# Three pairs of attention tiles, remainders in place, values at the end of the step

### What does this kernel compute?

```python
xn = modulate(layernorm(x), shift_a, scale_a)
q, k, v = heads(xn @ wq + bq), heads(xn @ wk + bk), heads(xn @ wv + bv)
scores = einsum('bhqd,bhkd->bhqk', q, k) / sqrt(hd)
out = einsum('bhqk,bhkd->bhqd', softmax(scores), v)
x = x + (merge(out) @ wo + bo)
x = x + (gelu(modulate(layernorm(x), shift_f, scale_f) @ w1 + b1) @ w2 + b2)
```

### Which lines change?

The tiles of the probabilities become three pairs deep: `p_hi` grows from four tiles to six, `p_lo` is laid over `p_full`, and the remainder is written where the exponential stood. The number of bytes stays the same. The exponential of a pair then waits for the values three pairs back, and the rounded copy waits only for its exponential. `attend` goes from the even slot, between the two kinds of scores, to the end of the odd slot that follows; the copy of a head's result goes from behind one exponential to ahead of the next one; the transfers of a head, and the reciprocals, follow one and two slots later. What the MLP's first steps wait for follows from the tiles. `POOL_KT` is empty, so GpSimd's part of the splitting has no work before or after.

```diff
--- before.py
+++ after.py
@@ -123,9 +123,11 @@
 
     TILE = T * 4
     p_place, pf_place, halves_place, attnT_place = take(8 * TILE), take(4 * TILE), take(4 * TILE), take(8 * TILE)
-    p_hi = at("p_hi", [P, 4, T], p_place)
-    p_lo = at("p_lo", [P, 4, T], p_place + 4 * TILE)
-    p_full = at("p_full", [P, 4, T], pf_place)
+    PAIRS = 3
+    assert pf_place == p_place + 8 * TILE
+    p_hi = at("p_hi", [P, 2 * PAIRS, T], p_place)
+    p_full = at("p_full", [P, 2 * PAIRS, T], p_place + 2 * PAIRS * TILE)
+    p_lo = at("p_lo", [P, 2 * PAIRS, T], p_place + 2 * PAIRS * TILE)
     u_place = take(2 * TILE)
     u_sb = at("u_sb", [VW, 2, T], u_place)
     rows = at("rows", [P, 2, T], u_place)
@@ -253,7 +255,7 @@
                        + [(32, "recip", 0, 0), (46, "recip", 0, 1), (62, "recip", 0, 2), (14, "recip", -1, 3)])
 
         ATTN_AT = [{37: (0, 0), 51: (0, 1)}, {3: (-1, 2), 18: (-1, 3), 47: (0, 0), 54: (0, 1)}]
-        RECIP_AT = {23: (0, 0), 39: (0, 1), 55: (0, 2), 7: (-1, 3)}
+        RECIP_AT = {25: (0, 0), 41: (0, 1), 57: (0, 2), 9: (-1, 3)}
 
 
         STACK_LATE = {45: [(1, 0)], 47: [(1, 1)], 48: [(1, 2)], 49: [(1, 3)], 57: [(1, 4)], 58: [(1, 5)], 60: [(1, 6)]}
@@ -313,6 +315,11 @@
 
         def splits_on_pool(n):
             return n % SUB in POOL_KT[n // 64]
+
+        def p_tiles(m):
+
+            first = 2 * ((m + 2) % PAIRS)
+            return slice(first, first + 2)
 
         def pair_split(eng, m):
 
@@ -465,7 +472,7 @@
 
                 def attend(b, live, tau):
 
-                    rel, h, kt0 = lagging(tau, 4)
+                    rel, h, kt0 = lagging(tau, 5)
                     for kt in (kt0, kt0 + 1) if rel in live else ():
                         n = 64 * (b + rel) + SUB * h + kt
                         pair_split(pe, n // 2)
@@ -479,9 +486,10 @@
                                 wait(pe, max_done, 32 * NB)
                         if kt == 0 and h % 8 == 0:
                             wait(pe, v_lo, 4 * (b + rel) + 2 + h // 4)
-                        pe.matmul(u_bank(NH * (b + rel) + h)[0:VW, :], r(v_op[:, kt, h, :]), r(p_hi[:, kt, :]),
+                        tile = p_tiles(n // 2).start + kt % 2
+                        pe.matmul(u_bank(NH * (b + rel) + h)[0:VW, :], r(v_op[:, kt, h, :]), r(p_hi[:, tile, :]),
                                   start=(kt == 0), stop=False)
-                        pe.matmul(u_bank(NH * (b + rel) + h)[0:VW, :], r(v_op[:, kt, h, :]), r(p_lo[:, kt, :]),
+                        pe.matmul(u_bank(NH * (b + rel) + h)[0:VW, :], r(v_op[:, kt, h, :]), r(p_lo[:, tile, :]),
                                   start=False, stop=(kt == TT - 1)).then_inc(av_done, 1)
 
                 def up(i, parts=range(KD)):
@@ -521,8 +529,6 @@
                             for e in range(2):
                                 pe.matmul(ST[e][:], r(stack[0:97, 1, t % RING, (s + e) * P:(s + e + 1) * P]),
                                           r(stack[0:97, 0, t % RING, :]), start=True, stop=True).then_inc(st_ready, 1)
-                        if tau % 2 == 0:
-                            attend(b, live, tau)
                         rel, h = (t + 4) // NH, (t + 4) % NH
                         if rel in live and tau % 2 == 0:
 
@@ -565,6 +571,8 @@
                             condition(1, h, k)
                         if b == -1 and tau in T_TURN_AT:
                             turn_condition(1, T_TURN_AT[tau])
+                        if tau % 2:
+                            attend(b, live, tau)
                         if b == NB - 1 and tau in UP_AT:
                             up(*UP_AT[tau])
 
@@ -611,11 +619,11 @@
 
                 for i in range(STEPS + 1):
                     if i == 0:
-                        attend(NB, {-1}, 0)
+                        attend(NB, {-1}, 1)
                     if UP_AT[63][0] < i + 1 < STEPS:
                         up(i + 1)
                     if i == 1:
-                        attend(NB, {-1}, 2)
+                        attend(NB, {-1}, 3)
                     if i:
                         down(i - 1)
                     if i == SPREAD_STEP:
@@ -728,19 +736,18 @@
                                 if f == 0:
                                     act.wait_ge(mod_done, 2)
                                 modulate_second(b + rel, f, f_bank(f))
-                        if 0 in live and tau % 2 == 0:
-
-                            m, pair = 32 * b + tau // 2, slice(tau % 4, tau % 4 + 2)
-                            wait(act, st_ready, 2 * m + 2)
-                            pair_split(act, m - 2)
-                            act.activation(p_full[:, pair, :], st_pair[:], ACT.Exp, scale=SCALE).then_inc(full_done, 1)
-                            wait(act, full_done, m + 1)
-                            wait(act, av_done, 2 * m - 2)
-                            act.activation(r(p_hi[:, pair, :]), p_full[:, pair, :], ACT.Copy).then_inc(exp_done, 1)
-                        if s == 2:
-                            rel, h = (0, t - 1) if t >= 1 else (-1, NH - 1)
+                        if s == 0:
+                            rel, h = (0, t - 2) if t >= 2 else (-1, t + NH - 2)
                             if rel in live:
                                 copy_u(b + rel, h)
+                        if 0 in live and tau % 2 == 0:
+
+                            m = 32 * b + tau // 2
+                            wait(act, st_ready, 2 * m + 2)
+                            wait(act, av_done, 2 * (m - PAIRS + 1))
+                            act.activation(p_full[:, p_tiles(m), :], st_pair[:], ACT.Exp, scale=SCALE).then_inc(full_done, 1)
+                            wait(act, full_done, m + 1)
+                            act.activation(r(p_hi[:, p_tiles(m), :]), p_full[:, p_tiles(m), :], ACT.Copy).then_inc(exp_done, 1)
                         if b == -1 and tau in T_COPY_AT:
                             copy_condition(1, T_COPY_AT[tau])
                         if b == -1 and tau in W_SPLIT_AT:
@@ -772,12 +779,12 @@
 
 
                 for i in range(STEPS):
-                    if i == 1:
-                        copy_u(NB - 1, NH - 1)
+                    if i < 2:
+                        copy_u(NB - 1, NH - 2 + i)
                     wait(act, h_ready, i + 1)
                     wait(act, hid_lo, i - 1)
                     if i < 2:
-                        pair_split(act, 32 * NB - 2)
+                        wait(act, av_done, 2 * (32 * NB - 2))
                     act.activation(hid_full[:, i % 2, :], HB[i % 2][:], ACT.Gelu,
                                    bias=vec[:, col["b1"] + i % KF:col["b1"] + i % KF + 1]).then_inc(gelu_done, 1)
                     if i in ATTN_STEP:
@@ -865,7 +872,8 @@
                     rel, h, kt = lagging(tau, 2)
                     n = 64 * (b + rel) + SUB * h + kt
                     if rel in live and tau % 2 == 0:
-                        mine = slice(kt, kt + 2 - splits_on_pool(n + 1))
+                        mine = p_tiles(n // 2)
+                        mine = slice(mine.start, mine.stop - splits_on_pool(n + 1))
                         wait(dve, exp_done, n // 2 + 1)
                         dve.tensor_tensor(r(p_lo[:, mine, :]), p_full[:, mine, :], p_hi[:, mine, :],
                                           ALU.subtract).then_inc(split_dve, 1)
@@ -993,7 +1001,7 @@
                         wait(dve, gelu_done, i + 1)
                         downs(dve, i - 1)
                         if i < 2:
-                            wait(dve, av_done, 64 * NB - 2 + 2 * i)
+                            wait(dve, av_done, 2 * (32 * NB - 2 + i))
                         dve.tensor_copy(r(hid[:, 2 * (i % 2) + HI, :]), hid_full[:, i % 2, :]).then_inc(hid_hi, 1)
                         wait(dve, hid_hi, i + 1)
                         dve.tensor_tensor(r(hid[:, 2 * (i % 2) + LO, :]), hid_full[:, i % 2, :],
@@ -1059,8 +1067,10 @@
                     rel, h, kt = lagging(tau, 1)
                     n = 64 * (b + rel) + SUB * h + kt
                     if rel in live and splits_on_pool(n):
+                        tile = p_tiles(n // 2).start + 1
                         wait(pool, exp_done, n // 2 + 1)
-                        pool.tensor_tensor(r(p_lo[:, kt, :]), p_full[:, kt, :], p_hi[:, kt, :],
+                        wait(pool, split_dve, n // 2 + 1)
+                        pool.tensor_tensor(r(p_lo[:, tile, :]), p_full[:, tile, :], p_hi[:, tile, :],
                                            ALU.subtract).then_inc(split_pool, 1)
 
                 def split_weight(n, h):
@@ -1206,7 +1216,7 @@
                             for i, parts in enumerate(STACK_PARTS):
                                 sp.dma_start(stack[HD * i:HD * (i + 1), :, h % RING, :],
                                              staging[HD * j:HD * (j + 1), parts, :]).then_inc(stack_landed[h % RING], DMA)
-                        if s == 0:
+                        if s == 1:
```

### What does the profiler show before the change?

How to read it: one execution, slowest core, us unless ns; L and a number is a source line. 1 busy time by engine, 2 the same in 40 slices (tenths; PEclk the granted TensorE clock), 3 DMA queues, 4 the chain that set the end, 5 groups by cost and what they waited for, 6 DMA issues and landing times.

```text
span 471.2 us, 7164 instructions; the slowest of 8 cores (463.7 to 471.2 us)
## 1 busy us (share of the span) xinstructions
PE 434.9 (92%) x1926; PEld 320.6 (68%) x1926; DVE 311.4 (66%) x408; ACT 248.3 (53%) x328; POOL 82.5 (18%) x81
## 2 busy tenths in 40 slices
PE   5876899999899988999997779999998999999997
PEld 5255156677577755877763547888886888888885
DVE  2351469989998886779889985654538764334423
ACT  0443038789887876678678983522222533333310
POOL 5258000131020202402021101050094000000000
PEclk9889699999999999899999999999999999999999
DMA  7799253253406165341604132732112335332102
GB/s 191 257 203 266 67 124 106 51 126 81 103 15 140 43 128 132 87 96 31 135 20 124 46 86 83 225 115 70 66 46 89 105 119 185 110 110 89 46 0 89
DMA packets 28533, 49.52 MB, mean 105 GB/s; under 512 B 6608, under 2 KB 6736, under 8 KB 28496
## 3 DMA queue, kind: packets, MB, share of 16 engines
q1 hardware_dynamic: 28496, 49.08, 39.0%
HBM read 29.92 MB, written 2.10 MB: 68 GB/s over the span
## 4 chain that ended last, share of the span: by engine, by line
PE 72%; DMA 7%; DVE 6%; issue 6%; ACT 5%; SPq 4%; POOL 0%; DVEq 0%; ACTq 0%; POOLq 0%
PE ps L500 16%; PE st_pair L604 9%; PE s_pair L604 9%; PE ps L444 7%; PE s_pair L533 5%; PE ps L482 4%; PE ps L396 4%; PE st_pair L522 4%; DMA stack<-staging 4%; PE ps L484 4%; PE ps L454 4%; DMA wt_raw_attn<-wt_attn 2%; SPq L1207 2%; PE st_pair L418 2%; PE ps L418 2%
## 5 line engine op out<-in xcount | busy, mean ns | idle before, releaser
L905 DVE TENSOR_REDUCE neg_max<-s_pair 128x2 f32<-128x1024 f32 x64 | 78.2, 1221 | 34.0 <-PE s_pair L533 33.5
L870 DVE TENSOR_TENSOR p_lo<-p_full,p_hi 128x1024 fp32r<-128x1024 f32 x64 | 79.1, 1237 | 0.2 <-ACT p_hi L739 0.2
L736 ACT ACTIVATE p_full<-st_pair 128x1024 f32<-128x1024 f32 x64 | 65.4, 1022 | 19.5 <-PE st_pair L522 18.1
L739 ACT ACTIVATE p_hi<-p_full 128x1024 fp32r<-128x1024 f32 x64 | 67.9, 1061 | 12.1 <-PE ps L484 3.7
L997 DVE CAST p_hi<-p_full 128x512 fp32r<-128x512 f32 x32 | 15.3, 479 | 63.2 <-PE s_pair L604 59.9
L482 PE MATMUL ps<-p_hi,v_op 128*65 128x512 f32 x120 | 47.6, 397 | 8.3 <-ACT u_sb L691 6.2
L661 ACT ACTIVATE w_ring<-raw 128x512 fp32r<-128x512 f32 x58 | 35.7, 628 | 35.3 <-PE s_pair L604 26.2
L781 ACT ACTIVATE p_full<-ps,vec 128x512 f32<-128x512 f32 x32 | 21.9, 686 | 60.6 <-PE ps L500 60.6
L604 PE MATMUL st_pair<-w_ring,p_hi 128*128 128x512 f32 x192 | 48.8, 390 | 1.1 <-DVE p_hi L999 1.1
L500 PE MATMUL ps<-xnT,w_ring 128*128 128x512 f32 x192 | 47.7, 394 | 1.6 <-ACT p_full L781 1.3
L533 PE MATMUL s_pair<-stack 96*128 96x512 f32 x128 | 42.7, 416 | 6.7 <-DMA stack<-staging 5.7
(11 more groups left out here) (137 smaller groups left out, 561.4 us busy)
## 6 DMA issues: line engine op xcount, KB each, us to landing
raw<-w SPq DMA_DIRECT2D x64, 256.0 KB, 2.8
stack<-staging SPq DMA_DIRECT2D x96, 128.0 KB, 2.4
halves<-u_sb SPq DMA_DIRECT2D x56, 64.0 KB, 2.0
wt_raw_attn<-wt_attn SPq DMA_DIRECT2D x4, 512.0 KB, 10.0
wt_raw_ffn<-wt_ffn SPq DMA_DIRECT2D x4, 512.0 KB, 16.6
xz<-x_part SPq DMA_DIRECT2D x2, 1024.0 KB, 7.1
xz<-x_part SPq DMA_DIRECT2D x2, 512.0 KB, 5.8
w_raw_k<-wk SPq DMA_DIRECT2D x2, 512.0 KB, 13.5
```

What stands on the lines that cost most here:

```text
L736: act.activation(p_full[:, pair, :], st_pair[:], ACT.Exp, scale=SCALE).then_inc(full_done, 1)
L739: act.activation(r(p_hi[:, pair, :]), p_full[:, pair, :], ACT.Copy).then_inc(exp_done, 1)
L870: dve.tensor_tensor(r(p_lo[:, mine, :]), p_full[:, mine, :], p_hi[:, mine, :], ALU.subtract).then_inc(split_dve, 1)
L905: dve.tensor_reduce(neg_max[:, h // 2 % 2, h % 2, s:s + 2], s_pair[:], AX.X, ALU.max, negate=True).then_inc(max_done, 1)
```

### What were the times without the change?

| what | value |
|---|---|
| time, median of 3 runs | 474.0 us (473.87 to 475.33) |
| time of the profiled execution | 472.71 us |
| its span on the slowest core | 471.2 us (the cores: 463.7 to 471.2) |
| TensorE busy | 434.9 us (92%) |
| VectorE busy | 311.4 us (66%) |
| ScalarE busy | 248.3 us (53%) |
| GpSimd busy | 82.5 us (18%) |
| mean granted TensorE clock, all cores | 0.978 to 0.993 |

### Did it help?

Run time went up by 2.6%.

| | before | after |
|---|---|---|
| time, median of 4 runs | 474.6 us (473.87 to 475.33) | 486.7 us (484.03 to 489.49) |
| ratio | | 1.0255 [1.0194, 1.0316] |
| time of the profiled execution | 472.71 us | 486.8 us |
| spans of the eight cores | 463.7 to 471.2 us | 476.7 to 485.3 us |
| mean granted TensorE clock, mean of the cores | 0.984 | 0.976 |

The changed kernel is slower by 12 us, and the interval lies clear of 1. Some executions of any of these kernels run some per cent slower with a lower clock on one half of the chip; ratios and singly given times further down leave them out, while a median may include them.

What follows compares the result with a forecast made beforehand. It took TensorE as nearly always the limit in attention, VectorE close behind. Two thirds of 9.1 us of removed waits, 6 us, gave 474.0 - 6 = 468.0 us, between 461.5 and 474.3 us.

Steps and rivals of the forecast that it cites:

- Only waits around the values change, and the rest costs nothing: Attention, roughly 60 to 300 us: no arithmetic added or removed, only waits and their places change; no cost given for later reciprocals.
- The 9.1 us of waits for the copy and for remainders are covered: TensorE's values in attention: 6.2 us waiting for ScalarE's copy and 1.8 + 1.1 us for remainders should be covered.
- A third of it comes back on the maxima, and two thirds, 6 us, reach the end: Where VectorE is nearly full, waits taken from TensorE return on the maxima; of 9.1 us, 6 us were counted as gain.
- ScalarE's rounding gets its tile free beforehand: ScalarE's rounding in attention, waiting 3.3 us for values, gets its tile free beforehand, which also brings remainders earlier.
- The strongest way to the other side is that the copy delays the exponential: Three quarters of the 575 ns copy delaying all 32 heads would lose 13.8 us against 9.1 won: about 479 us.
- The rest, the MLP above all, is unchanged: Outside the attention stretch, the MLP above all, no change in time was expected.

### Why was the prediction wrong?

The main cause of the 12 us is one line that the prediction did not price: the reciprocals of a head group start two slots later. The kernel before with that line alone took 487.8 us, ratio 1.0273 [1.022, 1.0326], as much as the whole change; the changed kernel with that line undone took 477.2 and 478.5 us instead of 486.7.

How it costs: the reciprocals free the tile of sums into which the next head's sums are transferred. SyncE issues its transfers in the order of the program; with the line in the kernel before it stands at that transfer until the reciprocals are split, and at the spread with the longest wait six stack transfers (3.97 us) wait behind it and then go out ahead of the rows of reciprocals. TensorE, whose turn for spreading them was not moved, waited 7.2 us for these rows (mean of the cores, none before), and 4.7 us for stacks (0.0 before). With two tiles of sums in turn, and the reciprocals as late as ever, the kernel took 474.2 us, ratio 1.0011 [0.9976, 1.0046]. So two slots cost nothing there without the blocked queue.

In the changed kernel the waits are 8.2 us for rows and 2.6 us for stacks. There the order of the queue is in part argued, since the second tile was not tried in it: at one spread the rows went out 4.6 us behind the split, behind sums, halves and three stacks, but SyncE had stood there for VectorE's `staging` and hardly for the reciprocals; at the last spread within a pass the rows came 2.0 us behind the split, as in the kernel before, and TensorE waited 3.40 us.

The steps of the prediction, one by one:

- Only waits around the values change, and the rest costs nothing: this is the step that failed. The prediction followed TensorE, ScalarE and VectorE around the values and put the later transfers and reciprocals at nothing, without a reason. That a fixed consumer stood behind them, and that the same queue feeds the scores, was to be read from the diff: reciprocals at slot 25, the next head's transfer at slot 25 and the spread at slot 32. They cost about 9 of the 12 us.
- The 9.1 us of waits for the copy and for remainders are covered: right. From 60 to 300 us on the slowest cores, 6.2 us for the copy became 0.3 and 2.9 us for remainders became none.
- A third of it comes back on the maxima, and two thirds, 6 us, reach the end: the kind was right, the size was not. That wait went from 0.6 to 5.6 us (mean of the cores, as all the following), 5 us where 3 had been allowed. With the reciprocals in their old slots nothing reached the end: the kernel took 477.2 and 478.5 us, some 4 us more than the kernel before, and the wait was 7.3 us. With the row-wise scores moved behind the projections besides, it took 474.0 us, ratio 1.0006 [0.9974, 1.0039]. In that kernel the waits for the copy and for remainders are down from 8.2 to 0.8 us, but the maxima are up from 0.6 to 5.3 us, waits for VectorE's `staging` from 0.6 to 3.1 and for stacks from 0.0 to 1.4; all waits together are 14.7 us against 14.1. How much of the 4 us between these two kernels runs through the wait on the maxima, which fell from 7.3 to 5.3 us, stays open.
- ScalarE's rounding gets its tile free beforehand: right, and worth little. The rounding waited 3.8 us for values before (3.3 and 0.5 us in its row, of which the forecast counted the first) and has no such wait after. Three pairs and remainders in place alone gave 473.4 us, ratio 0.9962 [0.9922, 1.0002].
- The strongest way to the other side is that the copy delays the exponential: not what happened. TensorE's wait for exponentials went from 1.8 to 1.4 us. The way that the time did take was not among those named.
- The rest, the MLP above all, is unchanged: the MLP is, but 5 us were lost at its door. From the last exponential to the first GELU the cores took 9.1 us instead of 4.1. TensorE waited 3.4 us for the rows there, and ScalarE then 5.3 us for the values of the last head but one, whose copy now goes ahead of the first GELU. With the reciprocals in their old slots and this copy left in its new place the stretch takes 4.2 us, so the loss comes with the late reciprocals and not from the copy's place alone.
- The clock was missing from the sum: its mean over the cores went from 0.984 to 0.976, some 4 us over the span. The drops in attention stand close to the new waits.

Neither three pairs alone nor the changed kernel with both corrections (reciprocals in their old slots, row-wise scores behind the projections) beat the kernel before by more than the interval. The 9.1 us of waits that the change removed did not become time: they came back, mostly as waits for VectorE.

### What carries over to other kernels?

When a change moves a step to a later slot, follow each semaphore that the step sets to its waiters, the queue that issues transfers above all, and look at what stands behind the waiter in that queue; a blocked transfer delays what has nothing to do with it. A long wait in the queue is not yet a loss: SyncE waited 33.3 us for reciprocals in a kernel where TensorE never waited for their rows, because the rows went out first behind the wait. A small tile that is reused at once (here 64 x 32 numbers) can chain a whole queue to one chain of small steps, and a second copy of it unchains them: in the kernel before with late reciprocals it was worth 13.6 us (487.8 to 474.2). Slack of a chain is to be counted to its consumer's fixed place before its start is moved.

### What did the runs show of the hardware?

TensorE's clock fell to its lower level behind single waits. In the kernel before with late reciprocals it stood still for 4.25 us on the slowest core; behind that, matmuls of 512 columns started every 0.43 us where 0.23 is usual, and from 180 to 183 us the granted clock was 0.50, that is 1.2 instead of 2.4 GHz. On that core TensorE from 170 to 200 us looks so (us; busy us of TensorE, its weight loads, VectorE, ScalarE, GpSimd; clock, DMA share, GB/s):

```profile
170.00:200.00 30.00, 24.88 (x104) 17.79 (x103) 21.17 (x21) 19.65 (x25) 4.89 (x5) 0.89 0.45 107
```

In the changed kernel the wait for the rows at this place was 2.96 to 3.04 us on all eight cores, and all of them lost the clock for 3.4 or 6.8 us, beginning between 171 and 180 us; all of them lost it again, beginning between 282 and 289 us, close to the next long wait. In the kernel before none did at the first place, two did near 187 us and four between 256 and 267 us, and none behind its last spread within a pass. The Trainium skill, TensorE: Matmul & The Clock Gate, "What's actually happening", puts it so: "the default state is throttled, and activity releases the throttle." By that rule, the trace agrees.

Issuing transfers takes SyncE's time as well: one took 0.5 to 0.7 us of its queue, six stacks in a row 3.97 us. So the order in which transfers are issued is worth microseconds.
